# Gathered table rows weighed on ScalarE and summed in groups of eight on VectorE

**Profiler page.** The page is one execution under the profiler, slowest core; times in us unless marked ns, Lnnn a source line. Parts: engine busy times, 40 slices in busy tenths (PEclk is TensorE's granted clock), DMA queues, the critical chain, the costliest instruction groups (busy, mean ns, idle before and its releaser), DMA issues. The chain is left out here.

```text
span 1720.3 us, 30268 instructions; the slowest of 8 cores (1707.2 to 1720.3 us)
## 1 busy us (share of the span) xinstructions
PE 1480.4 (86%) x8111; PEld 1020.6 (59%) x8111; DVE 1035.3 (60%) x3487; ACT 692.6 (40%) x1329; POOL 379.2 (22%) x542
## 2 busy tenths in 40 slices
PE   7988999899996788988668988998898998778787
PEld 4656567675576555566554565565565656565655
DVE  5656743555346555334768977977986775443534
ACT  3245452225531255423324544445444553333232
POOL 2100001000011000000248635824743740000200
PEclk9999998999998999888979998999999999998988
DMA  6300000000002300000011212222131211000000
GB/s 173 90 1 1 1 1 1 1 1 1 1 1 69 123 2 2 1 1 1 2 45 45 79 58 69 70 72 66 35 110 30 54 27 57 13 12 13 1 1 3
DMA packets 28795, 57.36 MB, mean 33 GB/s; under 512 B 14648, under 2 KB 18488, under 8 KB 27096
## 3 DMA queue, kind: packets, MB, share of 16 engines
q1 hardware_dynamic: 13272, 42.94, 8.1%
q0 software_dynamic: 15360, 12.49, 3.1%
HBM read 50.36 MB, written 0.10 MB: 29 GB/s over the span
## 5 line engine op out<-in xcount | busy, mean ns | idle before, releaser
L469 PE MATMUL psum<-nothing_bf,ident_bf 124*124 124x248 bf16 x2324 | 306.1, 292 | 68.5 <-PEq L454 52.9
L2651 PE MATMUL psum<-hidden,tables 128*128 128x372 f32 x768 | 316.4, 497 | 27.5 <-issue 14.0
L469 PEld LDWEIGHTS psum<-nothing_bf,ident_bf 124*124 124x124 bf16 x2324 | 279.4, 149 | 87.5 <-issue 83.9
L2316 POOL DMA_INDIRECT gathered_rows<-in_rows,picked_keys x192 | 248.9, 1296 | 96.3 <-issue 41.0
L2661 ACT ACTIVATE hidden<-psum 128x372 f32<-128x372 f32 x384 | 183.1, 481 | 196.7 <-PE psum L2624 147.1
L2624 PE MATMUL psum<-score_parts,pair_of_keys 128*128 128x372 f32 x384 | 236.6, 618 | 7.8 <-PEq L454 7.8
L2704 DVE SCALAR_TENSOR_TENSOR hidden<-psum,hidden 128x372 f32<-128x372 f32 x384 | 202.4, 535 | 37.8 <-ACT hidden L2661 16.5
L2651 PEld LDWEIGHTS psum<-hidden,tables 128*128 128x128 f32 x768 | 132.2, 193 | 106.2 <-issue 77.9
L1030 POOL TENSOR_TENSOR probs_t_of_part<-probs_t_of_part,weights_shared 124x124 f32<-124x124 f32 x48 | 23.5, 495 | 382.9 <-ACT probs_t_of_part L956 369.2
L2624 PEld LDWEIGHTS psum<-score_parts,pair_of_keys 128*128 128x128 f32 x384 | 74.8, 196 | 54.1 <-issue 11.0
L463 ACT ACT_TABLE_LOAD x47 | 60.3, 1283 | 94.5 <-PEq L454 94.4
(11 more groups left out here) (577 smaller groups left out, 2571.3 us busy)
## 6 DMA issues: line engine op xcount, KB each, us to landing
tables<-in_tables SPq DMA_DIRECT2D x8, 2048.0 KB, 8.4
windows<-in_x SPq DMA_DIRECT2D x12, 504.0 KB
score_parts<-score_parts SPq DMA_DIRECT2D x48, 93.0 KB
gathered_rows<-in_rows,picked_keys POOLq DMA_INDIRECT x192
layer_weights<-in_layers SPq DMA_DIRECT2D x5, 480.0 KB, 4.3
tables<-in_pack_late SPq DMA_DIRECT2D x1, 1872.0 KB, 7.9
weights_own<-in_pack_own SPq DMA_DIRECT2D x1, 1718.0 KB, 11.0
expert_hidden<-in_mixture SPq DMA_DIRECT2D x1, 1152.0 KB, 12.8
```

The lines of the kernel that those rows point to most:

```text
L469: pe.matmul(self.bank(bank)[0:P, 0:2 * P], self.identb[:, :], self.still[:, :], start=True, stop=True)
L2316: pool.indirect_dma_start(row, None, self.dram["rows"], bass.IndirectOffsetOnAxis(ap=self.KEYS[:, i:i + 1], axis=0))\
L2651: pe.matmul(KV(u), self.TABLES[u // 2][:, 128 * c:128 * c + 128], PK(m), start=(c == 0), stop=(c == NC - 1)).then_inc(s["pv_ready"], 1)
```

**Old kernel.**

| what | value |
|---|---|
| median of 3 runs | 1720.32 us (1717.02 to 1722.37) |
| time of the profiled execution | 1722.28 us |
| its span, slowest core | 1720.3 us |
| PE, DVE, ACT, POOL busy, share of the span | 86%, 60%, 40%, 22% |
| DVE row additions (L2329), 180 of them | 61.4 us, 341 ns each |
| DVE cut of the exponentials (L2704), 384 | 202.4 us, 535 ns each |
| POOL indirect DMAs (L2316), 192 | 248.9 us, 1296 ns each |
| first round, 920 to 940 us: PE, DVE, ACT, POOL busy | 17.87, 19.65, 9.62, 15.19 us |
| last round, 1340 to 1360 us: the same | 18.90, 15.68, 11.19, 15.87 us |
| DVE reduction of 124x832 numbers (L2306) | 1014 ns |
| first and last start of L2704 | 892.4 and 1416.4 us |

**Reference program.**

```python
scores, idx = jax.lax.top_k(sim, 16)
index = (idx[0][..., :, None] + idx[1][..., None, :] * 64).reshape(b, n, 8, 256)
score = (scores[0][..., :, None] + scores[1][..., None, :]).reshape(b, n, 8, 256)
final_scores, pk_idx = jax.lax.top_k(score, 16)
final_indices = jnp.take_along_axis(index, pk_idx, axis=-1)
final_scores = jax.nn.softmax(final_scores, axis=-1)
k = jnp.einsum('bnhk,bnhkd->bnhd', final_scores, keys_table[ind])
v = jnp.einsum('bnhk,bnhkd->bnhd', final_scores, values_table[ind])
```

**Patch.** The 48 rows are no longer added one by one on DVE. They are gathered in 6 groups of 8, into two buffers of 8 rows; ACT multiplies each row of a group in place by its weight, one row in a step, and DVE then sums the 8 rows with one reduction. PE adds the two groups of a tile as it turns them. POOL gathers group j + 2 when group j has been summed; in the attention block it now starts 16 gathers in place of 8. The ranking of the gathered tiles skips the seventeenth values, and with them the second `match_replace`. In the attention block `mark_picks` and `sum_keys` are done at iterations 0, 2, 4 and 3, 5, 7 (before at 3, 4, 6 and 7, 8, 9), and at the end of an iteration, behind DVE's copies.

```diff
-GATHERED, PICKS, RING = 3, 16, 8
-MARKS_AT, SUMS_AT = {3: 0, 4: 1, 6: 2}, {7: 0, 8: 1, 9: 2}
+GATHERED, PICKS, GROUP = 3, 16, 8
+MARKS_AT, SUMS_AT = {0: 0, 2: 1, 4: 2}, {3: 0, 5: 1, 7: 2}
+GROUPS = TAKEN // GROUP
...
                     self.whole_keys(pool, link)
-                    for i in range(RING):
-                        self.gather(pool, i)
+                    for j in range(2):
+                        self.gather(pool, j)
...
-                if t < GATHERED and g % 2:
-                    dve.max_index(...)
+                if t < GATHERED and g % 2:
+                    last = dve.max_index(...)
+                    if r:
+                        continue
                 last = dve.match_replace(out=sides[:, g], ...)
...
-    def weigh_row(self, dve, g, i):
...
-            ins = dve.scalar_tensor_tensor(total, row, weight, total, ALU.mult, ALU.add)
+    def gather(self, pool, j):
+        for r in range(GROUP):
+            at = self.KEYS[:, GROUP * j + r:GROUP * j + r + 1]
+            pool.indirect_dma_start(self.GATHER[:, j % 2, r, :], None, self.dram["rows"], bass.IndirectOffsetOnAxis(ap=at, axis=0))\
+                .then_inc(self.table_rows_here[j % 2], 16)
+    def weigh_row(self, act, g, j, r):
+        t, k = divmod(GROUP * j + r, PICKS)
+        row = self.GATHER[:, j % 2, r, :]
+        if r == 0:
+            act.wait_ge(self.table_rows_here[j % 2], 16 * GROUP * (GROUPS // 2 * g + j // 2 + 1))
+        act.activation(row, row, ACT.Copy, scale=self.WEIGHT[:, t, k:k + 1]).then_inc(self.s["rows_weighed"], 1)
+    def sum_rows(self, dve, j):
+        dve.wait_ge(s["rows_weighed"], GROUP * (j + 1))
+        dve.tensor_reduce(self.WEIGHED[:, j, :], self.GATHER[:, j % 2].rearrange("p r c -> p c r"), AX.X, ALU.add).then_inc(s["rows_summed"], 1)
...
-        weighed = lambda n: min(TAKEN, max(0, n - 3) * 4 // 7)
+        FROM, EVERY = (16, 13) if g == 0 else (4, 14)
+        group_at = lambda n: divmod(n - FROM, EVERY) if FROM <= n < FROM + EVERY * GROUPS else (GROUPS, 0)
+        SUMMED = FROM + EVERY * (GROUPS - 1) + GROUP + 1
...
+                        for j in range(GROUPS):
+                            t, half = divmod(j, 2)
+                            last = pe.matmul(self.bank(5)[:, P * t:P * t + P], self.WEIGHED[:, j, :], self.w("ident")[0:P, 0:P],
+                                             start=(half == 0), stop=(half == 1))
...
             def _(pool):
                 if g == 0:
-                    for i in range(RING):
-                        self.gather(pool, i)
+                    for j in range(2):
+                        self.gather(pool, j)
                 for n in range(N):
-                    for i in range(weighed(n) + RING, min(TAKEN, weighed(n + 1) + RING)):
-                        pool.wait_ge(s["rows_weighed"], i - RING + 1)
-                        self.gather(pool, i)
+                    j, r = group_at(n)
+                    if j + 2 < GROUPS and r == GROUP + 1:
+                        pool.wait_ge(s["rows_summed"], j + 1)
+                        self.gather(pool, j + 2)
                     t, at = divmod(n, STEP)
                     if more and t < NT and at == 11:
                         self.candidates(pool, t)
```

More of the change, by code:

```diff
@@ L310 @@
         "jobs_ready", "jobs_done", "windows_summed", "jobs_done_a", "jobs_done_d", "cuts_ready", "maxima_placed", "rows_cleared_0", "rows_cleared_1", "attention_taken",
-        "rows_weighed"]
+        "rows_weighed", "rows_summed"]
 class Semaphores:
@@ L385, in __init__ @@
         self.parts_here = [ctx.enter_context(nc.semaphore(f"score_parts_{u}_copied")) for u in range(len(UNITS))]
-        self.table_rows_here = [ctx.enter_context(nc.semaphore(f"table_rows_{i}_gathered")) for i in range(RING)]
+        self.table_rows_here = [ctx.enter_context(nc.semaphore(f"table_rows_{i}_gathered")) for i in range(2)]
         self.PS = ctx.enter_context(nc.psum_tensor("psum", [128, 8 * 512], F32))
@@ L883, in _ @@
                         self.cut_totals(dve, link)
[L884 to L887, removed]
                     for k in NEXT_AT.get(i - 1, ()) if following is not None else ():
@@ L904, in _ @@
                             self.pair_job_dve(dve, jobs, k)
+                    if following is not None and i in MARKS_AT:
+                        self.mark_picks(dve, MARKS_AT[i])
+                    if following is not None and i in SUMS_AT:
+                        self.sum_keys(dve, SUMS_AT[i])
             @block.scalar
@@ L2223, in rank_sides @@
                 dve.tensor_copy(self.SIDE_KEY[:, t], self.SIDE_AT[:, t])
-            dve.tensor_reduce(v16[:, :, 16], sides, AX.X, ALU.max).then_inc(s["sides_ranked"], 1)
+            some = slice(0, 4, 2 if t < GATHERED else 1)
+            dve.tensor_reduce(v16[:, some, 16], sides[:, some], AX.X, ALU.max).then_inc(s["sides_ranked"], 1)
             return
@@ L2230, in rank_sides @@
                 if t < GATHERED and g % 2:
-                    dve.max_index(self.SIDE_AT[:, t, g // 2, 8 * r:8 * r + 8], v16[:, g, 8 * r:8 * r + 8], sides[:, g])
+                    last = dve.max_index(self.SIDE_AT[:, t, g // 2, 8 * r:8 * r + 8], v16[:, g, 8 * r:8 * r + 8], sides[:, g])
+                    if r:
+                        continue
                 last = dve.match_replace(out=sides[:, g], in_to_replace=v16[:, g, 8 * r:8 * r + 8], in_values=sides[:, g], imm_value=LOWEST)
@@ L2244, in rank_pairs @@
         for h in range(2):
+            gathered = t < GATHERED and h == 1
+            pairs = cand[:, h, 0:PAIRED - 2] if gathered else cand[:, h, :]
             if step % 2 == 0:
-                last = dve.max(top[:, h, 8 * r:8 * r + 8], cand[:, h, :])
+                last = dve.max(top[:, h, 8 * r:8 * r + 8], pairs)
             else:
-                if t < GATHERED and h:
-                    dve.max_index(self.PAIR_AT[:, t, 8 * r:8 * r + 8], top[:, h, 8 * r:8 * r + 8], cand[:, h, :])
-                last = dve.match_replace(out=cand[:, h, :], in_to_replace=top[:, h, 8 * r:8 * r + 8], in_values=cand[:, h, :], imm_value=LOWEST)
+                if gathered:
+                    last = dve.max_index(self.PAIR_AT[:, t, 8 * r:8 * r + 8], top[:, h, 8 * r:8 * r + 8], pairs)
+                    if r:
+                        continue
+                last = dve.match_replace(out=pairs, in_to_replace=top[:, h, 8 * r:8 * r + 8], in_values=pairs, imm_value=LOWEST)
         if step < 4:
@@ L2311, in whole_keys @@
         link(pool.tensor_copy(self.KEYS, self.KEY_SUM))
[L2313 to L2317, removed]
-    def weigh_row(self, dve, g, i):
-        s = self.s
[L2322 to L2328, removed]
-            ins = dve.scalar_tensor_tensor(total, row, weight, total, ALU.mult, ALU.add)
-        ins.then_inc(s["rows_weighed"], 1)
+    def gather(self, pool, j):
[10 more added lines that the diff above has]
+    def sum_rows(self, dve, j):
+        s = self.s
+        dve.wait_ge(s["rows_weighed"], GROUP * (j + 1))
+        dve.tensor_reduce(self.WEIGHED[:, j, :], self.GATHER[:, j % 2].rearrange("p r c -> p c r"), AX.X, ALU.add).then_inc(s["rows_summed"], 1)
     def cut(self, dve, link):
@@ L2437, in _ @@
                 link(pool.memset(self.PAIR_KEY[:, :, PAIRED - 2:PAIRED], 0.0))
+                link(pool.memset(self.V16[:, :, 1:4:2, 16], LOWEST))
                 for t in range(NT):
@@ L2597, in key_pair @@
         more = g + 1 < PKH // 2
-        weighed = lambda n: min(TAKEN, max(0, n - 3) * 4 // 7)
-        TAKEN_BY = next(n for n in range(N) if weighed(n) == TAKEN)
+        FROM, EVERY = (16, 13) if g == 0 else (4, 14)
+        group_at = lambda n: divmod(n - FROM, EVERY) if FROM <= n < FROM + EVERY * GROUPS else (GROUPS, 0)
+        SUMMED = FROM + EVERY * (GROUPS - 1) + GROUP + 1
         sides = self.CW8[(g + 1) % 2]
@@ L2631, in _ @@
                         self.keep(pe, 0.5, 5)
-                    if n == TAKEN_BY + 2:
-                        pe.wait_ge(s["rows_weighed"], TAKEN)
+                    if n == SUMMED + 2:
+                        pe.wait_ge(s["rows_summed"], GROUPS)
                         pe.wait_ge(s["out_done"], 2)
-                        for t in range(GATHERED):
-                            last = pe.transpose(self.bank(5)[:, P * t:P * t + P], self.WEIGHED[:, t, :], self.w("ident")[0:P, 0:P])
+                        for j in range(GROUPS):
+                            t, half = divmod(j, 2)
+                            last = pe.matmul(self.bank(5)[:, P * t:P * t + P], self.WEIGHED[:, j, :], self.w("ident")[0:P, 0:P],
+                                             start=(half == 0), stop=(half == 1))
                         last.then_inc(s["turned"], 1)
@@ L2666, in _ @@
                         act.activation(self.RZ[:, 0:width(u)], SHARE(u), ACT.Copy).then_inc(s["reciprocals_ready"], 1)
-                    if n == TAKEN_BY + 3:
+                    j, r = group_at(n)
+                    if j < GROUPS and r < GROUP:
```

(11 more changed lines are left out.)

**Outcome.** The kernel now needs 4.0% more time.

The changed kernel takes 1787.46 us (median of 4 runs, 1783.77 to 1793.66), against 1719.23 us before (4 runs): a ratio of 1.0399, with a 95% interval of 1.0365 to 1.0433. It is 68 us slower, where 18.5 us were forecast, and it lies outside the forecast range. In some executions of these kernels the cores of one die show a lower granted clock than the others and the time is some per cent longer; they are left out of all times and ratios here. The profiled execution took 1788.06 us, with a span of 1786.1 us on its slowest core, core 6; before, the slowest was core 3. All cores became longer: their medians went from 1714.7 and 1712.2 us on the two dies to 1773.1 and 1775.7.

The account below looks back on a forecast made before the run. The prediction took DVE to bound the first three rounds' steps before, PE the last, and POOL's bursts to hold ranking rounds' middles after. Its terms, 16.5 + 5 + 3 - 6, gave 18.5 us more: 1739 us, range 1712 to 1758.

Parts of the forecast that it names:

- The end of the attention block: At three block ends, 16 gathers finish near 1046 us and all engines wait some 5.5 us each, 16.5 us.
- The first candidates: In round 0 they stand behind 25 us of gathers while DVE wants them at step 15: about 5 us lost.
- Bursts in the middle of a round: POOL holds ranking rounds at 1.05 us per step, as DVE did; late candidates cost about 1.5 us in rounds 1 and 2.
- DVE's saving: Per ranking round, 16.4 us of additions leave DVE, 7.5 us of reductions return; its work falls some 11 us, mostly not seen.
- The last round: The fourth round's steps stay with PE as the limit; no added time in the sum.
- ACT has room: In the ranking rounds, ACT can take the rows moved off DVE; no cost in the sum.
- the 6 us to be given back: Shorter first ranking gives back 3 us, and marks behind the copies in the attention block 3 us.
- The strongest way to the other side: Bursts hidden, block's end not waiting for gathers: three ranking rounds each gain 8 us, 1697 us; chance of faster 0.2.

Follow-up runs that it names:

- the kernel that has all remedies: Changed kernel with one group of 8 gathers in the attention block, gathers between the steps, next table's load at step 88 instead of 64: ratio 1.0043.

**Why the kernel became slower, and more than forecast.**

The main cause is the order of work on POOL. The change issues the indirect gathers in bursts of 8 and 16, POOL takes 1.6 us for each, and everything else that POOL must do, with the end of the attention block, stands behind the burst. With both bursts taken apart and the next table's load moved back, the time returned to 1.0043 (1.0002 to 1.0085) of the kernel before, from 1.0399; the weighing on ACT and the reduction on DVE were still there. With the load alone moved back it stayed at 1.0342.

The forecast added 16.5 us for the ends of three attention blocks, and for the rounds' steps 5 us and 3 us less 6 given back, 2 us in all. On core 0 the three blocks took 27 us more (137.4 to 164.2) and the steps 42 us more (390.5 to 432.1). So both terms were too small, and the greater miss is inside the rounds.

**The end of the attention block: direction right, size too small.** The prediction said that 16 gathers in the attention block would end near 1046 us and hold the next round back by 5.5 us, three times. With 8 gathers there in place of 16 and nothing else altered, the ratio fell from 1.0399 to 1.0196, half of the loss, and the three waits at the ends from 32.3 us to 1.5 us on core 0. The other way round, the kernel before with 16 gathers there became 2.9% slower (1.0252 to 1.0330), with 44.7 us of such waits in place of 9.9. From POOL's first key instruction to the key numbers it took 24.3 us in the changed kernel and 28.9 before, so the 5 us of earlier key numbers came as forecast. What failed is that the forecast took the end of the last gather for the end of the block. A round starts 4.4 us after the last gather's start before the change and 4.7 us after it, on the cores looked at; the 1.3 us of the gather are followed by some 3.2 us in which nothing runs on POOL. The block's end was tied to POOL already, with no slack, and each block became 7 to 9 us longer and not 5.5.

**The first candidates: right.** The forecast was 5 us lost where the first candidates of round 0 stand behind 25 us of gathers. DVE waited 10.5 us there in one piece on core 0, and 5.4 before, so the gathers added 5 us.

**Bursts in the middle of a round: right in kind, far too small.** The forecast had POOL hold the middle of a ranking round at the pace that DVE had held before, with 1.5 us lost to late candidates in each of two rounds. The steps of these two rounds took 10.9 and 8.5 us more on core 0, and those of the first 13.6. With the gathers put between the steps, and nothing else altered, they took 10.6, 6.4 and 6.5 us less; the two runs were 1765.5 and 1759.3 us against 1787.5, and DVE's waits for candidates fell from 28.3 to 6.8 us. POOL has the same work in both kernels, so the step that failed is the averaging: it set POOL's pace of 1.05 us per step against DVE's, as if the two ran side by side. Within a few steps they take turns instead. In the first round DVE reaches the candidates and stops for 10.5 us, and with it stop PE and then ACT; afterwards POOL, with the gathers behind it, waits 8.3 us for DVE's next ranking before it can form the next candidates.

**DVE's saving: nearly nothing.** The forecast took 48 additions of 341 ns off DVE in a round, 16.4 us, and put six reductions of 1.25 us back, a saving of 8.9 us. Both prices failed. The profile's durations of neighbouring instructions overlap, and from its start to the start of the next instruction an addition took 0.26 us, so that 48 of them are 12.5 us. A reduction lasts 1.92 us, 1.85 to the next start, so that six are 11.1 us. The saving is 1.4 us a round, and DVE was busy only 8.1 us less in the whole execution. So there was little on DVE to set against POOL's bursts. The 1.25 us had been estimated from a reduction of 832 numbers side by side in 1.01 us, while this one reads 1024 numbers across rows, 512 bytes apart. The Trainium skill says on the page SBUF — State Buffer, section Door 1: The DMA port swizzle, that SBUF is read in lines of 16 bytes and that an access which goes to a new line pays for it; 1.88 ns per number here against 1.22 agrees in direction with that. The two also differ in what they write, 128 numbers and 16, and no run with contiguous reads was made, so that it is the stride was argued and not shown.

**The last round: put at nothing, and it lost 8.6 us.** The forecast said that this round, in which nothing is ranked, stays with PE. On core 0 its steps took 92.7 us in place of 84.1; over the eight cores 91.5 to 94.5 in place of 82.6 to 86.9. It took 92.3 us in the kernel before with 16 gathers in the attention block too, where DVE still adds the rows, and 89.9 with both bursts taken apart and the load later. So the weighing is not needed for most of it; its cause stays open.

**The clock: a smaller part.** PE's granted clock was 0.941 as a mean on core 0 before, 0.930 after, and 0.938 with one group of gathers in the block. In the hole of the first round it is 0.51 over 910 to 920 us, its level of 1.2 GHz, where it was 1.00 before. At a round's start it was low before the change already: 0.66 over the first 10 us of the second, third and fourth round on core 0, after it 0.50, 0.83 and 0.66, and 1.00 with one group in the block, where PE no longer waits for POOL. A matmul of the scores took 646 ns as a mean in place of 618. The forecast had no term for this; what it costs by itself was not separated.

**What was not seen: a new wait on ACT.** ACT now weighs rows between exponentials and waits for the gathers itself, 20.6 us in all on the slowest core. One wait of 9.6 us coincides with the 2 MB load of the next table. Starting the load 24 steps later brought the longest such wait to 4.5 us and the ratio to 1.0342 (1.0311 to 1.0373), which does not part it clearly from 1.0399.

**ACT has room: right.** A row costs ACT 392 ns. The Trainium skill, on the page ScalarE: Activation LUTs, section What ACT_TABLE_LOAD costs, gives 186 ns and 0.833 ns per element, and about 93 ns more for a pointer operand; by that page the estimate for 128 elements is 386 ns, and the trace agrees. Here too neighbours overlap. Where ACT has no idle time, it starts the next exponential 0.65 us after the last, with the weighing of a row between them:

```profile
977.28 0.46 ACT L2675 ACTIVATE hidden<-psum 128x372 f32<-128x372 f32 x1
977.64 0.39 ACT L2334 ACTIVATE gathered_rows<-gathered_rows,row_weights 124x128 f32<-124x128 f32 x1
977.93 0.47 ACT L2675 ACTIVATE hidden<-psum 128x372 f32<-128x372 f32 x1
```

That is less than the 0.77 us of a step where the kernel before made 13 in 10 us. With the weighing left out of the kernel that has all remedies, DVE waited for exponentials 42.9 us and not less than the 40.6 with it, and the steps took 391.2 us in place of 398.3 on core 0. The weighing may cost a few microseconds, and is not what made the 68 us.

Of the 6 us to be given back, the 3 for the shorter first ranking fit the trace: the first score matmul of round 0 starts at 882.9 us as a mean of the eight cores, before at 885.4, though single cores lie up to 10 us apart.

The strongest way to the other side that the prediction named, that the block's end would not wait for the gathers, did not come about: it waited in all three rounds.

**What to carry to other kernels.**

Before work is grouped, look at the engine that issues it and not only at the engine that it relieves: a burst of n issues costs whoever waits behind it n times the issue time, even if the mean pace fits. Where blocks end for all engines, ask which engine's last instruction sets the end now; if it is the one that gets more to do, every microsecond there is paid by all. Do not weigh two engines that take turns through semaphores by the slower of their averages: follow the order over a few periods, or put the prompt consumer's work between the issues. And price an instruction that you take away by the distance from its start to the next one's start, and not by its duration.

**What the runs showed of the hardware that was not expected.**

An indirect gather of 124 rows holds POOL for 1.29 us, and in a burst the next follows 0.27 or 0.30 us later. Where POOL's gathers came last in a block, the next round started 4.0 to 5.0 us after the start of the last one, over all cores of the kernels before and after; with 8 gathers in the changed kernel's block it was 6.5 to 8.4 us on core 0, and the waits at the ends were gone. A DVE reduction of 124x1024 numbers taken 512 bytes apart takes 1.92 us, where 124x832 side by side take 1.01 us. Durations of neighbouring DVE instructions overlap by some 0.08 us, so that an addition of 0.34 us takes 0.26 us of DVE's time. A gather's landing, 3.7 us as a median, stretches to 10.3 us beside a 2 MB load, and to 5.1 us at most with that load started later.
